# A decoder's opening re-ordered: keys bounced ahead of queries, half of the distances loaded later, fewer filler products

## The chip, the cores and the metric

The kernel runs as one program on the 8 cores of one Trainium2 chip. No core waits for another. The time is device microseconds of the slowest core. Each core computes one batch element of the result, but runs most of the first layer for all eight, because the router of the first mixture of experts has a capacity that counts the tokens of all batch elements.

## The reference, cut to what matters

Input are x (8 x 256 x 128), a context of the same shape and distances (8 x 256 x 256), all float32. Two layers follow one another. Cut to what the change touches, in the order of computation for one batch element:

```
x   = x + rnn(layernorm(x))            # gates W x + b, then a linear recurrence over 256 tokens, then Wd
q   = Wq layernorm(x);  k, v = Wk ctx, Wv ctx
s   = q k / sqrt(8)  -  |dscale| * log(dist + 1e-9)      # 16 heads of 8 features
x   = x + Wo softmax(s) v
x   = x + moe(x)                        # top 2 of 8 experts, capacity over all tokens of the batch
x   = x + gated linear attention(x)     # second layer, own element only
x   = x + mLSTM(x, ctx)                 # forget gates: log sigmoid, cumulated; a running maximum of 256 steps
x   = x + moe(x)
```

The opening computes the first three lines for the first batch elements that a core takes.

## The kernel before, in words

A core calls its own batch element slot 0 and the others slots 1 to 7. For each slot there is an `rnn(k)` (norm, turn on TensorE, 6 gate products, tanh, scan, output product), a `proj(k)` (norm, keys and values, turn, query product, cutting of keys and queries in three bfloat16 parts) and 16 units of attention, a unit being two heads of one half of the tokens. Slots overlap: each engine's program is written out by generators that yield a due time in slots, and `together` merges them by that time. So the due times set only the order of an engine's instructions, not when they run. `rnn_at(k, step)` and `proj_at(k, step)` turn a step into a due time, with `RNN_AHEAD` and `PROJ_AHEAD` as offsets for single slots; `unit_at(unit)` is unit/16. TensorE issues a unit's scores two units ahead, and the first two at the due time of unit -1.

SP issues every DMA, in the order in which they are written, and waits in that order too. In `bounce_qk(k)` the three bfloat16 parts of queries and keys go to DRAM (`bounce_q`, `bounce_k`), and when all have landed they come back with features on 72 rows, in all nine pairs of parts (`qr`, `kr`): six DMAs of 192 KB, of 24 rows of 8 KB each. The scores L905 multiply `qr` with `kr`. Before, the first slot's queries and keys were cut together (L1351 to L1361, 512 columns, on VectorE) and bounced together. The distances of all eight slots were loaded ahead of everything but x and the first weights; ScalarE took the eight logarithms (L658) in one piece between two table loads.

`rnn_pack` holds the identity, the gate weights and the output weights `wd_rnn`; `att_pack` holds all weights of the attention. `keep_clock(n)` (L818) issues n products of zeros, whose result nobody reads, into a free bank; each is two instructions of 256 columns. Such fillers stand in the opening, around the combination of the first experts, and in the second layer. `set_buffers` (POOL memsets) fills `v_pad` and other buffers once. The second layer's running maximum `umax` is spread over partitions by L1159, a product with `row`, whose operands had 4 rows. Its operands' names `mix`, `rows` and `scratch` are parts of one tile.

L1254 is the normalisation's last step, L823 the turn, L844 the gate products, L1299 to L1310 candidate, product and scan, L853 the recurrent output, L867 and L870 keys and values, L882 the queries, L1403 the biased scores with their minimum on VectorE, L694 the exponential on ScalarE, L924 the turn of the probabilities, L946 the weighing of values, L1195 and L1009 the second layer's up and down products.

## Time and profile before

| | |
|---|---|
| median of 3 runs | 351.71 us (350.17 to 351.89) |
| the profiled execution | 350.84 us |
| its span, core 6, the slowest | 349.1 us |
| spans of the eight cores | 344.5 to 349.1 us |
| TensorE, ScalarE, VectorE, POOL busy | 91%, 69%, 68%, 20% of the span |
| chain that ended last | TensorE 66%, VectorE 12%, ScalarE 8%, issue 7%, DMA 4% |

The profile is of the slowest core, core 6. Busy TensorE time includes the filler products. The page's slices (8.7 us each) show three stages: an opening of five slices in which every engine is busy a half or less of the time, the attention with TensorE and ScalarE at nine tenths or more, and the second layer, in which TensorE alone is busy. The page's row of the granted clock falls in slices 3 to 6 and again near 300 us. The reader should take the list of cores first, then the chain of waits in order of time, then the timelines of single engines in the opening.

### The profile page before, as it was taken

How to read it: one execution, taken by the hardware profiler on the slowest of the kernel's cores; microseconds unless marked ns; L12 is line 12 of the kernel's file. 1: busy time of each engine (PE TensorE's matmuls, PEld its weight loads, DVE VectorE, ACT ScalarE, POOL GpSimd, SP SyncE). 2: the span in 40 equal slices, each digit the busy share in tenths (PEclk: the TensorE clock that was granted, in tenths of full speed). 3: DMA queues.
4: the chain of work that ended last, by engine and by line, in shares of the span. 5: the costliest groups of instructions: out<-in, count | busy, mean ns of one | idle time of the engine just before them, and what ended most of it. 6: DMA issues, size and time to landing. Idle time of an engine off the chain costs nothing.

```text
span 349.1 us, 8391 instructions; the slowest of 8 cores (344.5 to 349.1 us)
## 1 busy us (share of the span) xinstructions
PE 319.0 (91%) x2825; PEld 256.4 (73%) x2825; DVE 236.4 (68%) x969; ACT 241.4 (69%) x558; POOL 69.9 (20%) x94
## 2 busy tenths in 40 slices
PE   6864598999999999999999999999988998998996
PEld 3653485787677877877877777788857786887996
DVE  4266468969989978989987987767637584344212
ACT  1573059999999899989989989988972321305451
POOL 4142231232350232214214113000000130120000
PEclk9988559999999999999999999999999999779999
DMA  7802606916717506704304304924040000000000
GB/s 179 276 26 76 155 5 159 291 49 165 186 45 166 142 3 153 171 27 124 74 3 126 74 3 116 242 82 123 0 122 3 0 0 2 0 0 2 1 3 15
DMA packets 26115, 29.57 MB, mean 85 GB/s; under 512 B 2764, under 2 KB 21460, under 8 KB 24792
## 3 DMA queue, kind: packets, MB, share of 16 engines
q1 hardware_dynamic: 26072, 29.03, 32.3%
q8 instruction: 23, 0.38, 0.5%
q14 instruction: 20, 0.16, 0.2%
HBM read 24.70 MB, written 4.33 MB: 83 GB/s over the span
## 4 chain that ended last, share of the span: by engine, by line
PE 66%; DVE 12%; ACT 8%; issue 7%; DMA 4%; POOL 1%; SPq 1%; DVEq 0%; ACTq 0%; POOLq 0%
PE bank L924 12%; PE bank L1009 8%; PE bank L946 8%; PE bank L844 6%; PE bank L905 6%; PE bank L818 6%; ACT prob L694 4%; PE bank L1195 4%; PE bank L1028 3%; DMA kr<-bounce_k 2%; PE bank L853 2%; PE bank L823 2%; DVE mix L1299 2%; ACT pT L681 1%; DVE n_rnn_xn L1254 1%
## 5 line engine op out<-in xcount | busy, mean ns | idle before, releaser
L694 ACT ACTIVATE prob<-mix,mneg 128x256 f32<-128x256 f32 x256 | 120.3, 512 | 7.5 <-DVE mneg L1403 7.2
L1403 DVE CUSTOM_DVE_ANT_0 mix<-bank,nb 128x256 f32<-128x256 f32 x256 | 97.2, 418 | 20.7 <-PE bank L905 14.9
L924 PE MATMUL bank<-rnn_pack,prob 128*128 128x128 f32 x512 | 81.2, 281 | 0.1
L681 ACT COPY pT<-bank 128x512 f32<-128x512 f32 x112 | 65.1, 581 | 4.9 <-PE bank L924 4.4
L924 PEld LDWEIGHTS bank<-rnn_pack,prob 128*128 128x128 f32 x512 | 57.5, 142 | 14.8 <-issue 11.8
L905 PE MATMUL bank<-kr,qr 72*128 72x256 bf16 x256 | 50.2, 279 | 2.2 <-DMA kr<-bounce_k 2.0
L946 PE MATMUL bank<-pT,v_pad 128*32 128x128 f32 x1024 | 41.2, 278 | 3.1 <-ACT pT L681 3.0
L946 PEld LDWEIGHTS bank<-pT,v_pad 128*32 128x32 f32 x1024 | 24.3, 109 | 18.7 <-issue 10.6
L818 PE MATMUL bank<-idle_zeros 128*128 128x256 f32 x124 | 34.1, 431 | 2.2 <-POOL phalf L517 1.3
L844 PE MATMUL bank<-n_rnn_xnT,rnn_pack 128*128 128x256 f32 x96 | 31.6, 440 | 1.8 <-ACT n_rnn_xnT L635 0.9
L905 PEld LDWEIGHTS bank<-kr,qr 72*128 72x128 bf16 x256 | 25.1, 101 | 9.8 <-DMA kr<-bounce_k 2.4
L1009 PE MATMUL bank<-w_down,hid 128*128 128x128 f32 x256 | 31.1, 275 | 0.0
L818 PEld LDWEIGHTS bank<-idle_zeros 128*128 128x128 f32 x124 | 25.9, 216 | 6.7 <-POOL phalf L517 1.3
L1009 PEld LDWEIGHTS bank<-w_down,hid 128*128 128x128 f32 x256 | 30.2, 192 | 0.4
L649 ACT ACTIVATE mix<-bank,b_rnn_half 128x256 f32<-128x256 f32 x48 | 21.0, 477 | 8.5 <-PE bank L844 8.3
L844 PEld LDWEIGHTS bank<-n_rnn_xnT,rnn_pack 128*128 128x128 f32 x96 | 18.4, 223 | 5.3 <-ACT mix L649 1.9
L800 ACT ACTIVATE hid<-bank,later_pack 128x256 f32<-128x256 f32 x32 | 13.1, 476 | 11.9 <-PE bank L1195 11.7
L1403 DVE DVE_READ_ACCUMULATOR2_ANT mneg<- 128x1 f32 x256 | 21.2, 83 | 0.0
L1681 DVE SCALAR_TENSOR_TENSOR x_e<-bank,gate,x_e 128x128 f32<-128x128 f32 x16 | 4.9, 345 | 20.2 <-PE bank L1009 20.2
L563 POOL TENSOR_TENSOR mix<-mix,qk_p 128x512 f32<-128x512 f32 x7 | 8.1, 1163 | 47.7 <-DVE qk_p L1351 47.7
L853 PE MATMUL bank<-rnn_pack,mix 128*128 128x128 f32 x64 | 9.9, 303 | 8.1 <-DVE mix L1310 8.1
L635 ACT COPY n_rnn_xnT<-bank 128x256 f32<-128x256 f32 x10 | 3.8, 380 | 19.5 <-PE bank L823 19.4
(247 smaller groups left out, 458.9 us busy)
## 6 DMA issues: line engine op xcount, KB each, us to landing
qr<-bounce_q SPq DMA_DIRECT2D x24, 192.0 KB
kr<-bounce_k SPq DMA_DIRECT2D x24, 192.0 KB
w_up<-in_w_up SPq DMA_DIRECT2D x8, 512.0 KB, 8.3
w_down<-in_w_down SPq DMA_DIRECT2D x8, 512.0 KB, 10.5
nb<-in_dist SPq DMA_DIRECT2D x8, 256.0 KB, 7.0
bounce_q<-qk_p SPq DMA_DIRECT2D x8, 192.0 KB, 2.1
bounce_k<-qk_p SPq DMA_DIRECT2D x8, 192.0 KB, 2.3
later_pack<-in_later_pack SPq DMA_DIRECT2D x1, 1028.5 KB
```

Of the source, the lines that this page charges most:

```text
L649: last = nc.scalar.activation(dst[:, e], gate_bank(k, g)[:, e * S:(e + 1) * S], ACT.Tanh, bias=b_rnn_half[:, g * EH + e:g * EH + e + 1], s ...
L681: nc.scalar.copy(pT[:, unit % PT_RING], bank[TURN + unit % 2][:]).then_inc(pT_act.sem, 1)
L694: last = nc.scalar.activation(prob[:, unit % PROB_RING, j], sc[:, unit % SC_RING, j], ACT.Exp, scale=-1.0, bias=mneg[:, k % 2, col:col + 1])
L818: nc.tensor.matmul(bank[idle][:, 0:S], idle_zeros[:, 0:P], idle_zeros[:], start=True, stop=True)
L844: last = nc.tensor.matmul(gate_bank(k, g)[:, half(e)], w_rnn[:, c * P:(c + 1) * P], n_rnn.xnT[:], start=True, stop=True)
L853: last = nc.tensor.matmul(bank[RNN][:, tok(n)], hT[:, e, tok(n)], wd_rnn[:, e], start=(e == 0), stop=(e == EH - 1))
L905: last = nc.tensor.matmul(bank[SCORE + unit % 2][:, half(j)], qr[:, k % 2, h, tok(qt)], kr[:, k % 2, h, :], start=True, stop=True)
L924: last = nc.tensor.transpose(bank[TURN + unit % 2][:, tok(NT * j + kt)], prob[:, unit % PROB_RING, j, tok(kt)], ident[:])
L946: last = nc.tensor.matmul(bank[VALUE][g * GROUP:(g + 1) * GROUP, to:to + P], window, pT[:, unit % PT_RING, tok(NT * j + kt)], start=first, ...
L1009: last = nc.tensor.matmul(to[:, tok(n)], hid[:, e % HID_RING, c, tok(n)], w_down[:, e, c], start=(c == 0), stop=(c == FC - 1))
L1195: last = nc.tensor.matmul(bank[2 * (e % 2) + c2][:, half(c)], w_up[:, e, f:f + P], n_moe.xnT[:], start=True, stop=True)
L1403: last = nc.vector.tensor_tensor_reduce(sc[:, unit % SC_RING, j], bank[SCORE + unit % 2][:, j * S:(j + 1) * S], nb[:, k, qt], 1.0, BIG, AL ...
```

## The change

Opening: an own generator `opening` on each engine takes the place of `rnn(0)` and `proj(0)`, with due times in microseconds (`open_at`), and so does the order of `rnn(1)` (`SECOND_RNN`). `RNN_PACK` loses `wd_rnn`; the key, query, value and output weights with the key and query bias go to a new `ROW_PACK`, loaded ahead of the distances. Keys are cut and bounced alone, ahead of the queries. The queries' parts go to DRAM one by one, and come back in two halves of heads, so that the first four units wait for the first half only. Distances 4 to 7 are loaded behind `rnn_y`, and the logarithms are taken in two pieces. The POOL memsets stand ahead of the first norm. The first filler (5 products) is gone, the second slot's gates use other banks and aren't chained to the tanh, and other fillers stand in the opening (4, 10 and 3 products, for 5, 5 and 2 before). `proj(1)` comes 0.24 slot later. Keys, not queries, are now the side that is stored with a repeated part (`bounce_k` has 5 parts, `bounce_q` 3). Second layer: the filler ahead of L1159 has 5 products instead of 10, those of the tail 4 and 8 instead of 5 and 9; `umax` and `row` get 128 rows, of which 4 aren't zero. Three signals of the forget gate become one. Cut to its core:

```diff
-RNN_AHEAD = (0.65, 0.10, -0.01)
-PROJ_AHEAD = (-0.05, -0.01, -0.08)
+RNN_AHEAD = (None, None, -0.01)
+PROJ_AHEAD = (None, -0.25, -0.08)
+OPENING_US, SLOT_US = 29.0, 27.0
+SECOND_RNN = {0.05: 7.6, 0.08: 7.7, 0.11: 7.8, 0.19: 10.5, 0.22: 9.7, 0.25: 11.3, 0.27: 11.8, 0.285: 12.2, 0.3: 8.9,
+              0.36: 17.0, 0.375: 17.4, 0.42: 12.7, 0.435: 13.1, 0.45: 17.9, 0.465: 18.3, 0.55: 15.4, 0.565: 15.8,
+              0.6: 19.2, 0.615: 19.6, 0.75: 22.2, 0.76: 22.7, 0.61: 23.2, 0.01: 23.9, 0.5: 24.6, 0.8: 25.7, 0.89: 26.9,
+              0.99: 17.95, 0.97: 18.9}
...
+        def open_at(us):
+            return (us - OPENING_US) / SLOT_US
...
+            def spread(dst, bounce, shift, slot, arrived, h0=0, h1=H):
+                for s in range(PARTS):
+                    rows = slice(s * PARTS * HD, (s + 1) * PARTS * HD)
+                    src = bounce[shift * s:shift * s + PARTS].rearrange("a (d h) t -> (a d) h t", h=H)
+                    sp.dma_start(dst[rows, slot, h0:h1], src[:, h0:h1]).then_inc(arrived, 16)
...
             load_x(0)
             setup_load(sp, rnn_pack[:], a["rnn_pack"], rnn_weights_in)
             load_x(1)
-            for k in range(SLOTS):
-                sp.dma_start(nb[:, k], a["dist"][k]).then_inc(dist_loaded.sem, 16)
+            setup_load(sp, row_pack[:], a["row_pack"], row_in)
             load_ctx(0)
+            setup_load(sp, wd_rnn[:], a["wd_rnn"], rnn_out_in)
+            load_dist(0)
             setup_load(sp, att_pack[:], a["att_pack"], weights_in)
             load_ctx(1)
+            sp.wait_ge(rnn_y.sem, 1)
+            load_dist(1)
+            sp.wait_ge(k_cut, PARTS)
+            k_to_dram(k_out)
+            load_ctx(2)
+            sp.wait_ge(k_out, 32)
+            spread(kr, bounce_k, 1, 0, first_qr[0])
             load_x(2)
-            load_ctx(2)
-            bounce_qk(0)
+            for part in range(PARTS):
+                sp.wait_ge(q_cut, part + 1)
+                sp.dma_start(bounce_q[part], qk_p[:, 0, part]).then_inc(q_out, 16)
+            sp.wait_ge(q_out, 16 * PARTS)
+            for i in range(2):
+                spread(qr, bounce_q, 0, 0, first_qr[i], i * H // 2, (i + 1) * H // 2)
...
             pe.wait_ge(consts_set, CONSTS)
-            keep_clock(5, VALUE)
...
+            def opening():
+                yield open_at(6.4)
+                turn(0, bank[RNN], 0)
+                yield open_at(7.3)
...
+                yield open_at(10.0)
+                keys(0)
+                values(0)
+                yield open_at(14.0)
+                rnn_output(0)
+                yield open_at(15.9)
+                nc.tensor.matmul(bank[ROUTE][:, 0:NE], center[:], w_route[:, 0], start=True, stop=True).then_inc(fold_psum, 1)
+                keep_clock(4, VALUE)
+                yield open_at(18.4)
+                turn(1, bank[PROJ], 0)
+                yield open_at(19.3)
+                nc.tensor.matmul(bank[PROJ][:, S:2 * S], w_x[:, 0], n_att.xnT[:], start=True, stop=True).then_inc(q_psum.sem, 1)
+                yield open_at(20.2)
...
+                keep_clock(10, VALUE)
+                yield open_at(24.9)
...
+                yield open_at(27.5)
+                keep_clock(3, VALUE)
...
-                    if u == 0:
-                        pe.wait_ge(qr_in.sem, qr_in.at(k, qr_in.per))
+                    if unit == 0:
+                        pe.wait_ge(first_qr[0], 32 * PARTS)
+                    elif unit == H // 4:
+                        pe.wait_ge(first_qr[1], 16 * PARTS)
+                    elif u == 0:
+                        pe.wait_ge(qr_in.sem, qr_in.at(k - 1, qr_in.per))
...
-                keep_clock(10)
+                keep_clock(5)
...
-                    nc.tensor.matmul(bank[5 + h // 2][:, half(h % 2)], row[:, h], umax, start=True, stop=True).then_inc(mb_psum.sem, 1)
+                    nc.tensor.matmul(bank[5 + h // 2][:, half(h % 2)], row[:, h], umax_t[:], start=True, stop=True).then_inc(mb_psum.sem, 1)
...
-                keep_clock(5)
+                keep_clock(4)
                 pe.wait_ge(hvar_ready.sem, 1)
-                keep_clock(9)
+                keep_clock(8)
...
+                yield open_at(6.9)
...
+                yield open_at(11.0)
...
+                yield open_at(12.0)
+                take_logs(0)
+                yield open_at(18.8)
+                turn_out(1, bank[PROJ], 0)
+                yield open_at(20.0)
...
+                yield open_at(20.5)
+                take_logs(1)
```

In VectorE's opening the cuts of the keys stand between the scan and the recurrent output's sum, the third of them behind the norm; the cuts of the queries follow the query bias, and behind them come the folded router weights and the second slot's candidate, product and scan. Slot 2's first step of `rnn` has a due time just ahead of that scan, so the scan stands behind the wait for slot 2's x. In POOL's opening `set_buffers` is first; the sum of x and the output bias, which frees x's buffer for slot 2, stands behind the second norm.

## Rows read from the trace of the kernel before

**Rows 1.** The list of cores: span and mean granted clock.

```profile
core 1: 345.8 us, clock 0.970
...
core 6: 349.1 us, clock 0.956
```

**Rows 2.** The chain that ended last, core 6: start us, us, what.

```profile
35.66 7.32 DMA kr<-bounce_k
43.02 1.04 PE bank L905 x4
```

**Rows 3.** Timeline of TensorE, core 6, opening: start us, us, line, operation, idle before.

```profile
1.26 4.63 PE L818 MATMUL bank<-idle_zeros 128*128 128x256 f32 x10 [1.26 <-POOL phalf L517]
7.98 0.66 PE L823 MATMUL bank<-rnn_pack,n_rnn_xn 128*128 128x128 f32 x2 [2.08 <-DVE n_rnn_xn L1254]
9.10 5.12 PE L844 MATMUL bank<-n_rnn_xnT,rnn_pack 128*128 128x256 f32 x12 [0.46 <-ACT n_rnn_xnT L635]
```

**Rows 4.** Timeline of VectorE, core 6, opening.

```profile
5.13 2.70 DVE L1254 TENSOR_SCALAR n_rnn_xn<-x_in,n_rnn_mv,n_rnn_rstd 128x128 f32<-128x128 f32 x2 [0.88 <-POOL n_rnn_rstd L530]
...
19.44 0.42 DVE L1313 TENSOR_TENSOR x_in<-bank,x_in 128x256 f32<-128x256 f32 x1 [1.31 <-PE bank L853]
...
22.18 0.60 DVE L1254 TENSOR_SCALAR n_rnn_xn<-x_in,n_rnn_mv,n_rnn_rstd 128x128 f32<-128x128 f32 x2 [0.31 <-POOL n_rnn_rstd L530]
...
27.66 0.43 DVE L1351 CAST qk_p<-mix 128x512 bf16<-128x512 f32 x1 [3.00 <-ACT mix L673]
...
29.31 0.69 DVE L1361 TENSOR_TENSOR qk_p<-mix,qk_p 128x512 bf16<-128x512 f32 x1
```

**Rows 5.** Timeline of POOL, core 6, opening.

```profile
5.36 1.99 POOL L523 MEMSET v_pad<- 128x2208 f32 x1
```

**Rows 6.** The tile rnn_pack, core 6: landing after issue.

```profile
DMA to landing us min/median/max: 6.4/6.4/6.4
```

**Rows 7.** Timeline of SP, core 6: DMA issues.

```profile
1.23 0.42 SPq L433 DMA_DIRECT2D rnn_pack<-in_rnn_pack  x1
...
2.17 4.80 SPq L477 DMA_DIRECT2D nb<-in_dist  x8
...
33.66 0.37 SPq L466 DMA_DIRECT2D qr<-bounce_q  x1
```

**Rows 8.** Timeline of ScalarE, core 6, opening: the logarithms.

```profile
16.41 5.01 ACT L658 ACTIVATE nb<-nb,tiny 128x512 f32<-128x512 f32 x8
```

**Rows 9.** Windows, core 6: busy us of PE, PEld, DVE, ACT, POOL; granted clock; DMA.

```profile
43.00:51.20 8.20, 8.18 (x31) 6.39 (x32) 5.09 (x24) 4.46 (x11) 2.22 (x2) 0.50 0.01 2
51.20:70.00 18.80, 16.73 (x194) 12.64 (x194) 16.17 (x76) 17.44 (x43) 4.91 (x7) 1.00 0.81 213
```

**Rows 10.** Timeline of VectorE, core 6: second cut, seventh unit.

```profile
49.64 0.42 DVE L1358 CAST qk_p<-mix 128x512 bf16<-128x512 f32 x1
...
54.65 0.42 DVE L1403 CUSTOM_DVE_ANT_0 mix<-bank,nb 128x256 f32<-128x256 f32 x1
```

**Rows 11.** Timeline of TensorE, core 6: scores of unit 16.

```profile
67.23 0.38 PE L905 MATMUL bank<-kr,qr 72*128 72x256 bf16 x2
```

**Rows 12.** Timeline of VectorE, core 6: the running maximum.

```profile
294.86 0.68 DVE L1611 TENSOR_TENSOR_SCAN mix<-u 4x256 f32<-4x256 f32 x1
```

**Rows 13.** The chain that ended last, core 6, second layer.

```profile
293.09 4.51 PE bank L818 x20
297.60 1.06 PE bank L1159 x4
```

**Rows 14.** Windows, core 6, second layer.

```profile
296.00:311.00 15.00, 15.00 (x58) 12.56 (x57) 4.62 (x16) 2.81 (x9) 3.39 (x5) 0.66 0.00 0
```

**Rows 15.** Timeline of TensorE, core 1: the first scores.

```profile
43.96 1.03 PE L905 MATMUL bank<-kr,qr 72*128 72x256 bf16 x4 [2.33 <-DMA kr<-bounce_k]
```

**Rows 16.** The chain that ended last, core 1: up products.

```profile
313.12 3.56 PE bank L1195 x16
```

**Rows 17.** The chain that ended last, core 0: up products.

```profile
313.88 5.24 PE bank L1195 x16
```

More of the change, by code:

```diff
@@ L249, in decoder @@
         rows = scratch(0, 8, S, rows=MH)
-        ig, fsum, fmin, fabs, fln, fcum, umax, mrow = (rows[:, i] for i in range(8))
+        ig, fsum, fmin, fabs, fln, fcum, _, _ = (rows[:, i] for i in range(8))
+        umax = umax_t[0:MH, :]
         u36 = sb("u36", [36, S])
@@ L623, in second_moe @@
                 inverse_root(5, 0)
-            course(rnn, proj, attention, outcome, own_route, first_moe, combine, middle, tail, second_moe)
+            course(opening, rnn, proj, attention, outcome, own_route, first_moe, combine, middle, tail, second_moe)
         @block.scalar
@@ L802, in second_moe @@
                         last.then_inc(hid_ready[1].sem, 1)
-            course(rnn, proj, attention, outcome, own_route, first_moe, combine, middle, tail, second_moe)
+            course(opening, rnn, proj, attention, outcome, own_route, first_moe, combine, middle, tail, second_moe)
         @block.tensor
@@ L874, in proj @@
+            def proj(k):
+                yield proj_at(k, 0.05)
+                pe.wait_ge(qk_sb.sem, qk_sb.at(k - 1, 2))
+                if k >= 2:
+                    pe.wait_ge(lx_ready.sem, k - 1)
+                keys(k)
+                yield proj_at(k, 0.07)
+                values(k)
                 yield proj_at(k, 0.21)
@@ L1214, in second_moe @@
                         up(e + 2)
-            course(rnn, proj, attention, outcome, own_route, first_moe, combine, middle, tail, second_moe, known_ranks)
+            course(opening, rnn, proj, attention, outcome, own_route, first_moe, combine, middle, tail, second_moe, known_ranks)
         @block.vector
@@ L1684, in second_moe @@
                     dve.wait_ge(expert_added.sem, e + 1)
-            course(rnn, proj, attention, outcome, own_route, first_moe, combine, middle, tail, second_moe)
+            course(opening, rnn, proj, attention, outcome, own_route, first_moe, combine, middle, tail, second_moe)
 def _layout(inp):
@@ L1760, in _layout @@
     ctxT = put(i["ctx_1024"].transpose(0, 2, 1))
-    alone = {k: shared[k] for k in ("row", "b_down", "gate_bias", "w_up", "w_down")}
-    rnn_pack, later_pack = pack(RNN_PACK, shared), pack(LATER_PACK, shared)
+    alone = {k: shared[k] for k in ("wd_rnn", "row", "b_down", "gate_bias", "w_up", "w_down")}
+    rnn_pack, row_pack, later_pack = pack(RNN_PACK, shared), pack(ROW_PACK, shared), pack(LATER_PACK, shared)
     cores = []
```

440 lines of the change are left out of this document (266 added, 174 removed).

## The prediction

> **What bounds the kernel now.** I read the list of cores first: the slowest is core 6, 349.1 us at a mean granted clock of 0.956, while core 1 takes 345.8 us at 0.970 [rows 1]. The chain of waits comes next. It tells one thing about the start: the attention loop, which keeps TensorE busy nearly all the time, begins only at 43.02, and the last piece ahead of it is 7.32 us of DMA, the spreading of keys and queries from DRAM to `kr` and `qr` [rows 2]. All of 0 to 43 is a ladder of short steps, each waiting for the one before. From 43 to the end of the attention the engines are full, so what the opening gains comes off the end, if the loop doesn't lose it again. Then I read the timelines of the opening by engine, the windows around 43 to 70, and the chain after 290, where filler products stand on the path.
>
> **The opening, step by step (core 6).** The first filler ran from 1.26 to 5.89, before there was work, and the first turn waited until 7.98 [rows 3]. So taking the filler away costs no time by itself. Two things delayed that turn. The normalisation L1254 took 2.70 us beside a 1.99 us POOL memset [rows 4, 5]; the same pair takes 0.60 us elsewhere [rows 4]. `set_buffers` now stands ahead of it, and should be done by about 4.2, when the variance is ready. And `rnn_pack` landed 6.4 us after its issue at 1.23, about 7.6 [rows 6, 7]; without `wd_rnn` it is 451 instead of 579 KB (902 of 1158 columns), and by that share it lands near 6.3. I put the turn at 6.5: 1.5 us gained.
>
> The 12 gate instructions took 5.12 us from 9.10 [rows 3], 0.43 each, which is near the half-speed 0.46 of the filler. I let them run at that pace again, 7.6 to 12.7, and the gates' end to the finished recurrent output, 14.22 to 19.86 [rows 3, 4], as it was: 5.6 us. The second slot's gates are now put between them on TensorE, at full speed 4 x 0.45 us plus keys and values; that fits the scan's wait within some 0.3 us. So the output is ready near 18.6, against 19.86.
>
> Norm, turn, copy, query product and bias took 7.8 us before (19.86 to 27.66 [rows 4]), with 1.2 us of the other slot's work among them and a part at the lower clock. I take 5.2 us: 23.8. The logarithms are split: four ahead of the query and four behind it, each half with its two table loads, where eight took 5.01 us [rows 8]. The first half ends near 20 and hides behind the norm. The cuts took 2.34 us for 512 columns (27.66 to 30.00) [rows 4]; the queries' alone are half as wide, 1.3 us. The queries' parts are cut at 25.1 instead of 30.0: 4.9 us.
>
> From the cuts' end to the first scores it was 13.0 us: 3.6 for the bounce (the first spread was issued at 33.66 [rows 7]), then 9.4 for six spreads issued in 2.4 us, 1.15 MB. Now a last part of 64 KB has to go (2.4 us, a little under the whole) and three spreads of half the heads, a quarter of the bytes: 0.95 to begin, 7.0/4 = 1.8 of moving, 1.4 to land, 4.2 in all. That would be 6.6 us and a start at 31.7. But SP serves all in order: behind `rnn_y` (18.2) four distance loads, half of the 4.80 us that eight took [rows 7]; two key stores; the wait for their landing, near 24.8 because a megabyte of distances is in the rings ahead; three key spreads (1.2 us of issue, and half of the 7 us on the rings); `load_x(2)`; only then the queries' parts, from 26.4 to 27.6, landing near 30. That adds 2.6 us. VectorE's second scan also waits for `load_x(2)`, and TensorE's second recurrent output, ahead of the scores in its order, for the scan: near 32.5, just hidden. I take first scores at 34.3, bounds 31.7 and 37: **-8.7 us** (-11.3 to -6).
>
> The Trainium skill (DMA: Bandwidth & Descriptors, Anatomy of one DMA) gives about 2.0 us fixed plus bytes at 436 GB/s, a fit made for the gpsimd path. By it, the last queries' part and the half spread (288 KB) would take 2.2 and 2.7 us, the start would be at 30.0, and the total 1.7 us below the lower bound of my start; the whole spread would be 4.6 us by it where the rows show 9.4, so the rows decide.
>
> **The first slot of the attention.** The attention began at half clock (1.2 of 2.4 GHz): 0.50 over 43.0 to 51.2, behind a stretch in which TensorE did little, with TensorE busy 8.18 of 8.20 us; then 1.00 [rows 9]. After the change TensorE has again nothing from about 28.5 (the ten fillers' end) to 34 but one output, so I expect half clock for some 5 us again. New in this slot are three fillers (1.4 us at full, 2.8 at half clock, from 10 instructions in 4.63 [rows 3]) and the second slot's keys, values and turn: twice two instructions of 0.46 and a turn of 0.66 [rows 3], 2.5 us at half clock, half of that at full. So 2.6 to 5.3 us more of TensorE. Against it stand 2.1 us of idle time in 51.2 to 70 [rows 9] and the shorter stretch at half clock. I take **+2.5 us** (0 to +5).
>
> **A new wait at the second slot.** `PROJ_AHEAD[1]` goes from -0.01 to -0.25, so that every step of proj(1) comes 0.24 slot later. The second cut goes from 0.24 to 0.48 slot, behind the seventh unit's reductions. Those ended at 55.0, 12.0 us after the first scores; the cut was at 49.64 before [rows 10]. From that cut POOL's subtraction, bounce and spread take 1.7 + 13.0 = 14.7 us, so the operands land 26.7 us after the first scores. Unit 16's scores went out at 67.23, 24.2 after [rows 11]. TensorE would stand 2.5 us, with turns and weighings of units 14 and 15 queued behind it, and ACT behind those. Work added ahead of the cut shifts both alike. I take **+2.5 us** (0 to +5, the upper end if the clock falls in it).
>
> **The end.** Of the ten fillers after the qk products (4.51 us for 20 instructions) five remain. The running maximum was ready at 294.86 + 0.68 = 295.5 [rows 12], but L1159 began at 297.60, with the filler's end [rows 13]. The path is the filler's, and five fewer give **-2.0 us** (the maximum then comes last). L1159 now multiplies 128 rows instead of 4, same columns, same time. On core 6 the clock was 0.66 over 296 to 311 [rows 14]; core 1, at the full clock there, needs 345.8 - 43.96 = 301.8 us from first scores to end, core 6 349.1 - 43.0 = 306.1 [rows 1, 2, 15]. The stretch begins with the four-row products. I expect full rows to keep the clock there, bounds 0 and all of the 4.2 us: I take **-4.2 us**. In the tail 14 fillers become 12. At full clock 14 take 6.3 us (by the same 4.51 for 20 instructions), and end ahead of the last norm; two fewer gain nothing there but leave 0.9 us more of idle time. Core 0 already fell there: its 16 up products took 5.24 us against core 1's 3.56 [rows 16, 17]. I expect this on the slowest core: **+1.7 us** (0 to +1.7).
>
> Sum: -8.7 + 2.5 + 2.5 - 2.0 - 4.2 + 1.7 = -8.2 us. The profiled execution took 350.84 us (1.7 around the span), 0.9 under the median of the three. 350.8 - 8.2 = 342.6, and I give 342.5 as the time.
>
> **Rivals.**
> A, the opening is as fast as its order allows (chance 0.22): SP isn't behind, first scores at 31.7, and the second slot's operands come in time. 342.6 - 2.6 - 2.5 = 337.5. For it: rings that take small and large transfers side by side. Against: the landing of 7.32 us on the chain.
> B, the gain is given back in the loop (0.20): the second slot waits 5 us, the first grows by 5: 342.6 + 5 = 347.6. For it: 26.7 against 24.2 is late already.
> C, no change within 0.5% (0.05): B, and the clock at 300 still falls (+4.2): 351.8. A change that doesn't do what it says is here too: if x(2) comes late, VectorE holds the second recurrence and the first scores wait.
> D, slower (0.03): the second slot's operands wait behind SP. The SP queue is serial; if the key store waits for all distance loads and each wait adds to the next, first scores come at 43 as before, and the added 5 us of slot 0 and the wait of 2.5 stay: with the end's -4.5, 350.8 + 5 + 2.5 - 4.5 = 353.8. It decides from first scores later than about 42, for which 7 us more of DMA than the rows show would be needed.
>
> **Numbers.** Forecast 0.50 (own range 339 to 346), A 0.22, B 0.20, C 0.05, D 0.03. The range 336 to 348.5 leaves out C, D and the edges of A and B. Over 0.5% (1.8 us, about what a measurement of this kernel can tell from no change) faster: 0.92; within: 0.05; slower: 0.03.
>
> **What would show it.** First L905 at 34.3 (A: under 32); L1254 at 0.6 us; the first turn near 6.5; the key spread issued near 25; a wait of L905 for a DMA about 24 us later; no low clock at 300; a tail with 16 up products at 5.2 us. I am wrong if the query bounce isn't what comes last before the first scores, or if slot 0 takes its 25 us or over 32.

## The result and the profile after

The changed kernel takes 347.10 us (median) against 351.46 us for the kernel before; the ratio is 0.9874, with a 95% interval of 0.9858 to 0.9890. That is 4.4 us faster where 8.2 were forecast. The profiled execution took 348.29 us, with a span of 346.6 us on its slowest core, which is now core 4 (core 6 in [rows 1]). In some executions one die (cores 0 to 3 or 4 to 7) runs at a lower clock whatever the kernel; the ratios leave those out, and of the one profile that is such an execution, that of loads_cuts_pool, only cores 0 to 3 are used.

The list of cores of the changed kernel, span and mean granted clock:

```profile
core 1: 341.2 us, clock 0.980
...
core 4: 346.6 us, clock 0.975
...
core 6: 343.9 us, clock 0.980
```

Core 6 took 5.2 us less, but core 4 stands 2.7 us behind it. A program's time is that of its slowest core, so I compare stages by the mean over the eight cores. The table takes it from ScalarE's exponentials (L694 before, L787 after). A slot has 16 units of two exponentials; "8 to 12" is from the start of the ninth unit to that of the thirteenth.

| mean of 8 cores, us | before | after |
|---|---|---|
| start to the first exponential | 44.6 | 37.6 |
| first slot, units 0 to 8 | 13.1 | 14.7 |
| units 8 to 12 | 6.0 | 9.3 |
| units 12 to 16 | 5.7 | 6.3 |
| second slot | 26.7 | 27.2 |
| the other six | 160.1 | 160.4 |
| last exponential to the end | 90.5 | 88.2 |

The opening gains 7.0 us and the first slot gives 5.5 back (24.8 to 30.3). The end gains 2.4. These are two single executions. In the runs below the start of kernels with the same code there moves by up to 1.5 us: with the old opening the first exponential comes at 44.6 to 46.1, and the new kernel's first slot takes 29.2 to 30.3 us.

Timeline of TensorE, core 6, opening, for [rows 3] (columns as there):

```profile
6.46 0.66 PE L916 MATMUL bank<-rnn_pack,n_rnn_xn 128*128 128x128 f32 x2 [6.46 <-DVE n_rnn_xn L1386]
7.58 5.31 PE L924 MATMUL bank<-n_rnn_xnT,rnn_pack 128*128 128x256 f32 x12 [0.46 <-ACT n_rnn_xnT L703]
...
33.54 2.04 PE L933 MATMUL bank<-wd_rnn,mix 128*128 128x128 f32 x8 [5.13 <-DVE mix L1513]
36.37 1.04 PE L1037 MATMUL bank<-kr,qr 72*128 72x256 bf16 x4 [0.79 <-DMA qr<-bounce_q]
37.20 2.77 PE L911 MATMUL bank<-idle_zeros 128*128 128x256 f32 x6
```

Timeline of SP, core 6, for [rows 7]:

```profile
25.89 1.38 SPq L483 DMA_DIRECT2D kr<-bounce_k  x3
27.39 0.37 SPq L471 DMA_DIRECT2D x_in<-in_x  x1
27.80 1.37 SPq L534 DMA_DIRECT2D bounce_q<-qk_p  x3
32.28 2.35 SPq L483 DMA_DIRECT2D qr<-bounce_q  x6
```

Timeline of VectorE, core 6, for [rows 4] (the normalisation, the last cut of the query, the wait for x(2)):

```profile
5.71 0.60 DVE L1386 TENSOR_SCALAR n_rnn_xn<-x_in,n_rnn_mv,n_rnn_rstd 128x128 f32<-128x128 f32 x2 [0.89 <-POOL n_rnn_rstd L585]
...
24.95 0.43 DVE L1477 TENSOR_TENSOR qk_p<-mix,qk_p 128x256 bf16<-128x256 f32 x1
...
31.73 0.49 DVE L1396 BATCH_NORM_STATS2 n_rnn_stats<-x_in 128x6 f32<-128x128 f32 x2 [4.69 <-DMA x_in<-in_x]
```

The query was cut by 25.38, its parts left at 27.80, behind the key spread and x(2), and the spread of the queries could be issued at 32.28. On its other side TensorE's recurrence L933 waited for the scan behind x(2), and then ran at half clock. The three fillers L911 took 2.77 us right behind the first scores.

What the first slot lost is in the next three fences. Timeline of POOL, core 6:

```profile
48.55 1.16 POOL L631 TENSOR_TENSOR mix<-mix,qk_p 128x512 f32<-128x512 f32 x1 [9.07 <-DVE qk_p L1545]
50.27 1.15 POOL L634 TENSOR_TENSOR qk_p<-mix,qk_p 128x512 bf16<-128x512 f32 x1 [0.55 <-DVE qk_p L1548]
51.41 1.57 POOL L637 TENSOR_SCALAR nb<-nb,dscale_abs 128x512 f32<-128x512 f32 x1
52.94 0.62 POOL L618 TENSOR_SCALAR mix<-mix 128x512 f32<-128x512 f32 x1
53.53 0.62 POOL L621 TENSOR_SCALAR mix<-mix 128x512 f32<-128x512 f32 x1
```

Timeline of VectorE, core 6:

```profile
54.27 0.69 DVE L1508 SCALAR_TENSOR_TENSOR mix<-mix 128x512 f32<-128x512 f32 x1 [2.34 <-POOL mix L621]
```

Timeline of TensorE, core 6:

```profile
56.41 1.56 PE L933 MATMUL bank<-wd_rnn,mix 128*128 128x128 f32 x8 [3.07 <-DVE mix L1513]
...
65.82 0.39 PE L1037 MATMUL bank<-kr,qr 72*128 72x256 bf16 x2 [0.39 <-DMA kr<-bounce_k]
```

POOL did the second slot's subtractions and its bias multiplication (L631, L634, L637) ahead of the third slot's gates (L618, L621). VectorE stood 2.34 us for them and TensorE 3.07 us for VectorE. TensorE's clock then fell to half, as the windows of core 6 show (columns as in [rows 9]):

```profile
56.00:61.00 5.00, 4.59 (x37) 3.65 (x38) 2.92 (x15) 2.69 (x7) 0.00 (x0) 0.66 0.77 174
61.00:66.00 5.00, 4.61 (x60) 3.44 (x58) 4.94 (x29) 5.00 (x14) 2.08 (x3) 1.00 1.00 242
```

TensorE's wait for VectorE (3.07 us here) is on all eight cores. The one I had forecast, for the second slot's operands (L1037 for `kr`), is 0.39 us here. On core 4 it is 2.5 us, and 6.8 us of half clock follow it; that makes core 4 the slowest. TensorE, core 4:

```profile
67.30 0.61 PE L1037 MATMUL bank<-kr,qr 72*128 72x256 bf16 x2 [2.52 <-DMA kr<-bounce_k]
```

At the end, the four products now start with the maximum, at 293.90, and not with the fillers' end. Core 6 was at 0.66 over 296 to 311 [rows 14] and has 0.95 now, but the half clock comes later, in the norm ahead of the last expert layer. TensorE, core 6:

```profile
293.90 1.10 PE L1291 MATMUL bank<-umax_t,row 128*128 128x256 f32 x4 [0.24 <-DVE umax_t L1780]
...
300.52 5.74 PE L911 MATMUL bank<-idle_zeros 128*128 128x256 f32 x24
307.89 0.44 PE L916 MATMUL bank<-rnn_pack,n_moe_xn 128*128 128x128 f32 x2 [1.63 <-DVE n_moe_xn L1386]
308.79 0.61 PE L1316 MATMUL bank<-att_pack,n_moe_xnT 128*128 128x8 f32 x4 [0.46 <-ACT n_moe_xnT L703]
309.25 5.39 PE L1327 MATMUL bank<-n_moe_xnT,w_up 128*128 128x256 f32 x16
```

The sixteen up products took 5.39 us (3.56 at the full clock [rows 16]). Five of eight cores show half clock there, between 307 and 314; two show it near 301, where it costs nothing now (87.1 us from the last exponential to the end, as on core 4, which has none).

### The profile page after: what moved, and what is told of

It is laid out like the page before. It is cut to its first block, busy times and chain, and to the rows that moved or that the text cites. A ratio compares the mean times of both kernels' runs of the same rounds, so it can differ in the third digit from the quotient of the medians.

```text
span 346.6 us, 8399 instructions; the slowest of 8 cores (341.2 to 346.6 us)
## 1 busy us (share of the span) xinstructions
PE 311.4 (90%) x2821; PEld 250.9 (72%) x2821; DVE 233.9 (68%) x973; ACT 244.4 (71%) x560; POOL 69.6 (20%) x95
## 4 chain that ended last, share of the span: by engine, by line
PE 60%; DVE 12%; DMA 9%; issue 8%; ACT 7%; SPq 2%; POOL 1%; DVEq 0%; POOLq 0%; ACTq 0%
PE bank L1056 12%; PE bank L1141 8%; PE bank L1078 7%; PE bank L1037 5%; PE bank L924 5%; PE bank L1327 4%; ACT prob L787 4%; DMA kr<-bounce_k 3%; PE bank L1160 3%; DMA bounce_k<-qk_p 2%; PE bank L911 2%; DVE mix L1572 2%; PE bank L916 2%; PE bank L933 2%; DVE mix L1413 1%
## 5 line engine op out<-in xcount | busy, mean ns | idle before, releaser
L787 ACT ACTIVATE prob<-mix,mneg 128x256 f32<-128x256 f32 x256 | 120.4, 510 | 15.2 <-DVE mneg L1572 15.1
L1056 PE MATMUL bank<-rnn_pack,prob 128*128 128x128 f32 x512 | 82.6, 285 | 0.1
L1056 PEld LDWEIGHTS bank<-rnn_pack,prob 128*128 128x128 f32 x512 | 58.8, 144 | 15.3 <-issue 12.4
L1037 PE MATMUL bank<-kr,qr 72*128 72x256 bf16 x256 | 50.6, 280 | 3.4 <-DMA kr<-bounce_k 2.5
L1078 PE MATMUL bank<-pT,v_pad 128*32 128x128 f32 x1024 | 42.1, 283 | 3.1 <-ACT pT L774 2.9
L1037 PEld LDWEIGHTS bank<-kr,qr 72*128 72x128 bf16 x256 | 24.9, 101 | 10.6 <-DMA kr<-bounce_k 2.8
L911 PE MATMUL bank<-idle_zeros 128*128 128x256 f32 x120 | 29.9, 398 | 1.0 <-ACT y_exp L834 1.0
L924 PE MATMUL bank<-n_rnn_xnT,rnn_pack 128*128 128x256 f32 x96 | 29.4, 418 | 1.1 <-ACT n_rnn_xnT L703 1.1
L911 PEld LDWEIGHTS bank<-idle_zeros 128*128 128x128 f32 x120 | 22.8, 197 | 4.6 <-ACT y_exp L834 1.1
L893 ACT ACTIVATE hid<-bank,later_pack 128x256 f32<-128x256 f32 x32 | 13.1, 476 | 11.9 <-PE bank L1327 11.7
L924 PEld LDWEIGHTS bank<-n_rnn_xnT,rnn_pack 128*128 128x128 f32 x96 | 17.6, 211 | 3.4 <-ACT n_rnn_xnT L703 1.7
L631 POOL TENSOR_TENSOR mix<-mix,qk_p 128x512 f32<-128x512 f32 x7 | 8.1, 1163 | 54.9 <-DVE qk_p L1545 54.9
L933 PE MATMUL bank<-wd_rnn,mix 128*128 128x128 f32 x64 | 10.0, 304 | 10.0 <-DVE mix L1513 9.7
```

Of the source, the lines that this page charges most:

```text
L787: last = nc.scalar.activation(prob[:, unit % PROB_RING, j], sc[:, unit % SC_RING, j], ACT.Exp, scale=-1.0, bias=mneg[:, k % 2, col:col + 1])
L911: nc.tensor.matmul(bank[idle][:, 0:S], idle_zeros[:, 0:P], idle_zeros[:], start=True, stop=True)
L924: ins = nc.tensor.matmul(gate_bank(k, g)[:, half(e)], w_rnn[:, c * P:(c + 1) * P], n_rnn.xnT[:], start=True, stop=True)
L933: last = nc.tensor.matmul(bank[RNN][:, tok(n)], hT[:, e, tok(n)], wd_rnn[:, e], start=(e == 0), stop=(e == EH - 1))
L1037: last = nc.tensor.matmul(bank[SCORE + unit % 2][:, half(j)], qr[:, k % 2, h, tok(qt)], kr[:, k % 2, h, :], start=True, stop=True)
L1056: last = nc.tensor.transpose(bank[TURN + unit % 2][:, tok(NT * j + kt)], prob[:, unit % PROB_RING, j, tok(kt)], ident[:])
```

## The experiments

Ratios are to the kernel before on the same chip, each with its 95% interval. Stage times are means over the eight cores of the profiled execution.

### The end

**late_only**: kernel before with the late changes alone (but for the three signals of the forget gate that become one).

```
-        row = sb("row", [MH, MH, P])
+        row = sb("row", [P, MH, P])
+        umax_t = sb("umax_t", [P, S])
-                keep_clock(10)
+                keep_clock(5)
-                keep_clock(5)
+                keep_clock(4)
-                keep_clock(9)
+                keep_clock(8)
```

> The kernel before with the changes near the end alone (128-row operands for the four products behind the running maximum, fillers 5, 4 and 8 for 10, 5 and 9); its opening is untouched. My theory: the new kernel's last 2 to 3 us come from here and the rest, some 2 us, from the opening. On core 6 the last exponential to the end was 92.3 us before and 87.1 in the new kernel; on most cores 90.6 to 88.7. So this alone gives -2.0 (five fillers) on every core, and -2 more on the cores whose clock fell near 300, less 1.7 where it falls in the tail: 351.5 - 2.5 = 349 us, ratio 0.993. Rival: the end gave nothing that the opening's earlier finish didn't need, and the clock at 300 depends on what ran earlier: 351.5, ratio 1.000. Other rival: the end gives the 4.5 us of the prediction: 347, ratio 0.987, and the opening gives nothing.

Measured: 0.9964 (0.9939 to 0.9988), 1.3 us (0.4 to 2.1). The theory had 2.5, its rivals 0 and 4.5. So the end gives 1.3 us on the slowest core. The other 3.1 are put down to the opening by subtraction; the opening alone was not run. **fill_only** (fillers alone) and **rows_only** (128 rows alone) part the two.

```
 fill_only, against the kernel before
-                keep_clock(10)
+                keep_clock(5)
-                keep_clock(5)
+                keep_clock(4)
-                keep_clock(9)
+                keep_clock(8)
 rows_only, against the kernel before
-        row = sb("row", [MH, MH, P])
+        row = sb("row", [P, MH, P])
+        umax_t = sb("umax_t", [P, S])
```

> The kernel before with fewer fillers near the end alone (5, 4 and 8), and the four-row products as they were; against late_only (the same and 128-row products, ratio 0.9964) it parts the two late changes. Theory 1 (the rows kept the clock, the fillers gave their time): the stretches of half clock at 299 to 310 that three or four cores of the kernel before show are there again, on the slowest core 6.8 us and more, and the gain is 0 to 1 us: ratio 0.998 to 1.000. Theory 2 (the rows did nothing; the half clock behind 300 falls on a core or not by what the fillers leave idle): as late_only, 0.996, with half clock on most cores at 300 or at 310 and some of 6.8 us.

> The kernel before with 128-row operands for the four products behind the running maximum alone, and the fillers as they were (10, 5 and 9). Theory 1 (the rows act on the clock near 300 by themselves, and the fall that comes later at 310 takes it back on the slowest core): no core has more than 3.4 us of half clock between 296 and 306, some have 3.4 to 6.8 at 310 to 319, and the last exponential to the end is 88.9 to 92 on each: ratio 0.998 to 1.000. Theory 2 (the rows do nothing): stretches of 10.2 us at 298 to 310 on two or three cores, as in the kernel before, ratio 1.000.

Measured: fill_only 0.9958 (0.9931 to 0.9985), rows_only 0.9975 (0.9949 to 1.0001). In fill_only cores 1, 3 and 4 have 10.2 us of half clock from 298 to 301 on, like cores 3 and 6 of the kernel before. In both kernels with 128 rows and the old opening no core has over 3.4 us of it in that stretch. So near 300 the rows do what I expected of them. But half clock comes in the next layer: in rows_only for 3.4 us on six cores between 312 and 319, in late_only for 6.8 us on four. It does so without the rows too: in fill_only for 6.8 us on cores 2, 6 and 7, from 310 to 312 on. Windows of core 6 of late_only:

```profile
296.00:311.00 15.00, 12.61 (x67) 9.97 (x66) 7.56 (x26) 3.03 (x10) 4.08 (x6) 1.00 0.00 0
311.00:318.00 7.00, 6.80 (x18) 5.64 (x19) 2.56 (x13) 3.74 (x9) 0.00 (x0) 0.52 0.00 0
```

From the last exponential to the end such a core needs 90.4 us, one without half clock 87.0. In rows_only it is 90.4 us on the six cores and 88.7 on the one core without half clock; in the kernel before it was 92.3 at worst. So the rows take away one place where the clock falls and leave the other, which then sets the slowest core, and both changes together give no more than the fillers alone.

**tail_back** and **tail_more**: the new kernel with the tail fillers of before, and with three more behind the last head's products.

```
 tail_back
-                keep_clock(4)
+                keep_clock(5)
-                keep_clock(8)
+                keep_clock(9)
 tail_more
-                keep_clock(8)
+                keep_clock(11)
```

> The new kernel with the two tail fillers as they were (5 and 9 instructions for 4 and 8). Theory: the clock at 310 falls on five of eight cores because TensorE is idle 0.9 us longer there; the sixteen up products take 5.2 us on those cores and 3.56 on the others. With the fillers back they take 3.56 on all of them: last exponential to end 87.1 on each core, and -1.0 to -1.7 us on the slowest: 345.7, ratio to the kernel before 0.983. Rival: the fall does not come from the two instructions, and the tail is the same: 347.1, ratio 0.9874, with the longer fillers hidden ahead of the last norm.

> The new kernel with 11 fillers for 8 behind the last head's products (15 instead of 12 there, 1.4 us more at full clock), which end at 307.7 instead of 306.3 on core 6, just ahead of the turn that waits for the norm at 307.9. Theory (the half clock at 307 to 314 comes from TensorE's idle time there, 1.63 us ahead of the turn): no half clock there on most cores, sixteen up products in 3.7 us on each, last exponential to end 87.1 instead of 88.7: 347.1 - 1.5 = 345.6, ratio 0.983. Rival (it comes from what the engine does before, or whatever it does): as tail_back, which had two more of them and the fall on seven cores: 0.987. Second rival: on a core that comes there at half clock the fillers take twice their time and stand on the path: slower by 1 to 2 us.

Measured: tail_back 0.9869 (0.9843 to 0.9895), the half clock on seven cores, 88.5 us to the end. So the two fillers that the change takes out there are not its cause; that theory fell. tail_more 0.9852 (0.9807 to 0.9896), and no core has it at 306 to 314. Timelines of TensorE, core 6, first of tail_back, then of tail_more:

```profile
307.61 0.44 PE L916 MATMUL bank<-rnn_pack,n_moe_xn 128*128 128x128 f32 x2 [1.08 <-DVE n_moe_xn L1386]
...
308.98 5.39 PE L1327 MATMUL bank<-n_moe_xnT,w_up 128*128 128x256 f32 x16
```

```profile
306.85 0.44 PE L916 MATMUL bank<-rnn_pack,n_moe_xn 128*128 128x128 f32 x2 [0.34 <-DVE n_moe_xn L1386]
307.75 0.61 PE L1316 MATMUL bank<-att_pack,n_moe_xnT 128*128 128x8 f32 x4 [0.46 <-ACT n_moe_xnT L703]
308.22 3.70 PE L1327 MATMUL bank<-n_moe_xnT,w_up 128*128 128x256 f32 x16
```

The idle time ahead of the turn is 1.63 us in the new kernel, 1.08 in tail_back, 0.34 in tail_more, and with the last alone the up products ran at full clock. The single cores say the same: over the three kernels 14 cores stood for 1.08 us or more ahead of the turn and 12 of them fell to half clock there; 10 stood for less than 0.4 us and none fell. In tail_more the end took 87.1 us on five cores and 87.9 on the three that come to the fillers at half clock (near 302), where these stand on the path. The ratio's interval overlaps the new kernel's.

### The first slot

**pool_bias_later** and **cuts_pool**: POOL's bias multiplication behind the third slot's gates; and with it the second slot's cuts 0.1 slot earlier.

```
 pool_bias_later
-                yield proj_at(k, 0.63)
+                yield proj_at(k, 0.85 if k == 1 else 0.63)
 cuts_pool, besides
         def proj_at(k, step):
+            if k == 1 and step in (0.44, 0.55, 0.56):
+                step -= 0.1
```

> The new kernel with one step moved: POOL's bias multiplication for the second slot (1.57 us) comes behind the two multiplications for the third slot's recurrence, instead of ahead. Theory 1 (POOL's order costs the first slot): TensorE's stand of 3.08 us for the third recurrent output shrinks to 1.5 us or less, and the half clock that follows it (3.4 us at 1.2 GHz, 1.7 us of loss) goes: first scores to the second slot's scores 1.5 to 3.5 us shorter, 347.1 - 2.5 = 344.6, ratio 0.980. Theory 2 (the second slot's operands limit that slot): the operands land when they do, 26.7 us behind the first scores, and TensorE waits for them instead, 347.1 +- 0.5, ratio 0.987, with a wait of 2 us and more of L1037 for a DMA.

> The kernel of the run before it (POOL's bias multiplication for the second slot behind the third slot's recurrence) and besides the cuts of the second slot's operands, their subtraction and stores 0.1 slot (2.5 us) earlier. Theory 1: POOL's order is the cost; the earlier cuts put their 1.15 us subtraction ahead of the third slot's multiplications with more room, so it is as the run before or up to 1 us better, 344.0, ratio 0.979. Theory 2: the landing of the operands is the cost; only this one is faster than the new kernel, by up to 2.5 us: 344.6, and the run before is not.

Measured: 0.9888 (0.9849 to 0.9927) and 0.9869 (0.9826 to 0.9912); neither can be told from the new kernel, in whole. But units 8 to 12 took 7.4 and 6.0 us against 9.3 (6.0 is what they took before), so POOL's order is what costs there. What it gave back comes four units later: units 12 to 16 took 7.9 and 7.7 us against 6.3, and the second slot 28.1 and 28.4 against 27.2. Timeline of TensorE, core 6, cuts_pool:

```profile
54.84 1.13 PE L935 MATMUL bank<-wd_rnn,mix 128*128 128x128 f32 x8 [0.76 <-DVE mix L1515]
...
65.51 0.39 PE L1039 MATMUL bank<-kr,qr 72*128 72x256 bf16 x2 [3.14 <-DMA kr<-bounce_k]
```

This wait is 1.9 to 3.4 us on all eight cores. The two waits stand one behind the other, and each hides the other. A candidate for what makes the second one long stands in SP's queue, right behind the spread: 2.6 MB of later weights.

**loads_wait** and **loads_cuts_pool**: SP holds these loads until the operands have landed; alone, and with the edits of cuts_pool.

```
             bounce_qk(1)
+            sp.wait_ge(qr_in.sem, qr_in.at(0, qr_in.per))
             experts_in(0, 0)
```

> The new kernel, but SP waits for the second slot's operands to land before it issues the loads that stand behind them in its queue (w_up, w_down, later_pack, row, ctx_tok: some 2.6 MB). In the run in which POOL's order and the cuts were mended, unit 12's exponential came up to 3.7 us earlier than in the new kernel, but unit 16's came at the same time: TensorE waited 4.7 to 6.5 us for kr. Its spread, issued at 54.6 to 55.7, landed near 64 to 67, where the same spread in the opening, with nothing behind it, lands in 4 to 5.5 us. Theory (contention): these loads share the rings with the spread and double its time. With them held back it lands in 6 us, 3 to 4 us sooner; in this kernel alone the POOL wait then stands last, so only what the new kernel waits for kr goes (0.2 to 2.5 us, and on the cores where it came the half clock behind it): 347.1 - 1 = 346, ratio 0.984. Rival: the spread is slow by itself (three transfers of 72-row parts, six of them): no change, 0.9874.

> The same hold of the loads, with the second slot's cuts 0.1 slot earlier and POOL's bias multiplication behind the third slot's recurrence. Theory (the wait of the first slot has two heads, POOL's order and the landing of kr under contention; each alone hides the other): now both are gone, the second slot's exponential comes 26 to 27 us after the first (29.4 to 30.5 in the new kernel, 24.5 to 25.4 before), no half clock in 60 to 75: 347.1 - 3.5 = 343.6, ratio 0.977. Rival: kr still lands behind 64, and the ratio stays near that of the two edits without the hold (0.987).

The 4.7 to 6.5 us named for loads_wait add the wait of the weight load to that of the product, which pass at the same time; the wait is the 1.9 to 3.4 us above. The 10.4 us named for spread_loads_wait below are counted twice in the same way.

Measured: 0.9906 (0.9862 to 0.9950) and 0.9958 (0.9924 to 0.9993). The second is slower than the new kernel; the first can't be told from it. In the second the two waits shrank (units 8 to 12 in 6.3 us, 12 to 16 in 6.0), but the first slot took 28.5 us, not the 26 to 27 of the theory, and held loads are loads that come later. Behind the next slot's operands stands a megabyte of weights too, and core 3 of both kernels has 10.2 us of half clock from 91 to 92 on. Timeline of TensorE, core 3, loads_wait, third slot:

```profile
94.12 0.61 PE L1038 MATMUL bank<-kr,qr 72*128 72x256 bf16 x2 [3.15 <-DMA kr<-bounce_k]
```

The slowest core decides: in loads_cuts_pool the mean core took 342.6 us and the slowest 347.9, on the mean of the compared executions; in the new kernel 343.1 and 345.2.

**spread_loads** and **spread_loads_wait**: all edits together (those of cuts_pool, no_filler3 and sp_order), each quarter of the experts a slot later; in the second SP also waits for each landing.

```
             bounce_qk(1)
+            sp.wait_ge(qr_in.sem, qr_in.at(0, qr_in.per))
-            experts_in(0, 0)
-                if k - 1 < EXPERT_LOADS:
-                    experts_in(0, k - 1)
+                if k - 2 < EXPERT_LOADS:
+                    sp.wait_ge(qr_in.sem, qr_in.at(k - 1, qr_in.per))
+                    experts_in(0, k - 2)
```

(spread_loads has it without the two waits.)

> The new kernel with the edits that mended something each put together: no three fillers behind the first scores, the queries' parts ahead of the key spread in SP's queue, the second slot's cuts 0.1 slot earlier, POOL's bias multiplication behind the third slot's recurrence; and every quarter of the experts' weights (1 MB) is issued a slot later, so that behind the second slot's operands stand 1.6 MB of loads for 2.6 MB. Theory (the path of the first slot is POOL's order, then the landing of kr under these loads, and the loads are hidden anyway): first exponential near 36.6, the units 8 to 12 in 6.0 us (9.3 in the new kernel), the second slot's exponential 27 us after the first (30.0): 347.1 - 4 = 343, ratio 0.976. Rival (the landing of kr stays near 29 us after the first scores, whatever is ahead of it): as no_filler3 alone, 345.7, ratio 0.984. Third: the weights come too late for the first expert layer, and the end is longer.

> The same as spread_loads, and SP also waits for the landing of each slot's operands before it issues what stands behind them. With the whole 2.6 MB held back (loads_wait) the half clock went from slot 1 to slot 2 on core 3, where TensorE then waited 10.4 us in all for kr, and the ratio was 0.991 against 0.987. Theory (that came from the weights, which met the third slot's operands in the rings): with them a slot later the wait does no harm, and kr lands in 6 to 8 us in each slot: 0.5 to 1 us better than spread_loads, ratio 0.974. Rival (SP, held back, comes late with x_in and the next slot's operands): slower than spread_loads, by 2 us and more, with half clock in slot 1 or 2 on some cores.

Measured: 0.9847 (0.9794 to 0.9899) and 0.9823 (0.9771 to 0.9876). The intervals overlap; the stages don't: units 12 to 16 took 8.7 and 6.3 us, the second slot 28.7 and 27.3, the first slot in all 29.3 and 27.0 (30.3 in the new kernel, 24.8 before). SP, core 5, spread_loads, and TensorE's wait:

```profile
55.05 1.34 SPq L485 DMA_DIRECT2D kr<-bounce_k  x3
56.44 0.41 SPq L461 DMA_DIRECT2D later_pack<-in_later_pack  x1
```

```profile
65.30 0.61 PE L1035 MATMUL bank<-kr,qr 72*128 72x256 bf16 x2 [3.76 <-DMA kr<-bounce_k]
```

The same core in spread_loads_wait, where SP's next issue marks the landing:

```profile
53.07 1.34 SPq L485 DMA_DIRECT2D kr<-bounce_k  x3
61.43 0.36 SPq L461 DMA_DIRECT2D later_pack<-in_later_pack  x1
```

```profile
61.46 0.39 PE L1037 MATMUL bank<-kr,qr 72*128 72x256 bf16 x2 [1.25 <-DMA kr<-bounce_k]
```

From the first issue of `kr` to its landing: 10.2 us with loads behind it and 8.4 without; on the mean of the eight cores 9.8 (9.0 to 10.3) and 8.4 (7.8 to 8.8). A load issued later does slow a spread that is under way, by 1.4 us here, not by the 3 to 4 us of the expectation. The size is less sure than the direction: in cuts_pool, with 2.6 MB behind it, the mean is 9.4 us (8.9 to 10.0), and in best_tail below, where the loads are held too, 8.6 (8.0 to 9.8).

### The start

**no_filler3**, **sp_order**, **no3_sp**: no three fillers behind the first scores; another order of SP's queue; both.

```
 no_filler3
-                yield open_at(27.5)
-                keep_clock(3, VALUE)
 sp_order
-            sp.wait_ge(rnn_y.sem, 1)
-            load_dist(1)
-
             sp.wait_ge(k_cut, PARTS)
             k_to_dram(k_out)
+            sp.wait_ge(rnn_y.sem, 1)
+            load_dist(1)
             load_ctx(2)
-            sp.wait_ge(k_out, 32)
-            spread(kr, bounce_k, 1, 0, first_qr[0])
             load_x(2)
             for part in range(PARTS):
                 sp.wait_ge(q_cut, part + 1)
                 sp.dma_start(bounce_q[part], qk_p[:, 0, part]).then_inc(q_out, 16)
+            sp.wait_ge(k_out, 32)
+            spread(kr, bounce_k, 1, 0, first_qr[0])
```

> The new kernel without the three fillers behind the first scores (2.77 us at half clock on core 4, 36.1 to 38.9). Theory: they stand on the path, as the second unit's scores come behind them: the first slot is 1.5 to 2.7 us shorter up to its eighth unit, but the third slot's recurrence and the landing of kr, which follow from the cuts, shift with it, so that all of it is kept: 345, ratio 0.981. Rival 1: they keep TensorE busy while it waits for the clock, and without them the half clock lasts as much longer: 347.1, ratio 0.987. Rival 2: TensorE waits for the biased scores there anyway, so that nothing is gained.

> The new kernel with SP's queue in the opening in another order: the key store ahead of the second half of the distances, and the queries' parts ahead of the wait for the key store and the key spread. In the new kernel the queries' parts, cut by 25.0, are issued at 27.4 to 28.8 and land at 31.9, and the first scores come at 35.3 (core 4). Theory (the order of SP's queue costs the start): parts issued 1.5 to 2 us sooner, first scores at 33.5; the second slot's operands come after the first scores by a fixed time, so the gain stays: 347.1 - 1.7 = 345.4, ratio 0.982. Rival: the first scores wait for the second recurrence, which waits for x_in (landed at 31.3), or for the key spread, which now comes behind: 35.3 again, 347.1, ratio 0.987.

> Of the five edits the two that stand alone: no three fillers behind the first scores, and the queries' parts ahead of the key spread in SP's queue. One gave 0.9839, the other 0.9861, against 0.9874 of the new kernel. If they add up: first exponential at 36.6, 29.2 us to the second slot's: 347.1 - 1.4 - 0.8 = 344.9, ratio 0.981. If the landing of kr takes back what the earlier start gives: as no_filler3, 345.7, ratio 0.984.

Measured: 0.9839 (0.9808 to 0.9870), 0.9861 (0.9830 to 0.9893), 0.9858 (0.9793 to 0.9923). All three intervals overlap the new kernel's. Without the fillers the first slot took 29.3 us for 30.3, 13.7 of it up to unit 8 for 14.7, and the half clock there lasted 10.2 us on every core, where it lasted 6.8 on six of eight. But tail_back, which has the fillers and the new kernel's opening, took 29.2 and 13.8 (tail_more 29.8 and 14.7). So what the fillers cost lies between nothing and 1.0 us and isn't settled. In sp_order the first exponential comes at 36.4 for 37.6, less than the 1.7 us expected; over all profiles it comes at 36.4 to 37.5 with this order and at 37.5 to 38.1 without it, some 0.8 us on their means. The sum of the two edits is not settled by no3_sp, whose interval holds both; its profiled execution has 341.1 us on the mean core against 343.7.

**best_tail**: spread_loads_wait with tail_more's `keep_clock(11)`.

> spread_loads_wait (0.9823: no three fillers, query parts ahead of the key spread, earlier cuts, POOL's bias multiplication later, weights a slot later, loads behind each landing) with the longer tail filler of tail_more. Slot 0 took 27.0 us on the mean of the cores there, against 30.3 in the new kernel and 24.8 before. If the longer tail filler keeps the clock: mean of the cores 1.2 us less, ratio 0.978. If not: 0.982.

Measured: 343.92 us (median), 0.9771 (0.9727 to 0.9816), better than both kernels: 7.3 us under the kernel before on the same chip. The list of its cores:

```profile
core 0: 336.9 us, clock 0.990
core 1: 336.3 us, clock 0.990
...
core 6: 342.0 us, clock 0.980
```

The last exponential to the end is 87.0 to 87.9 us on all cores. The slowest core still waits 2.0 us for `kr` in the first slot.

## Why the prediction was wrong

Against the forecast of -8.2 us stand -4.4. By late_only, -1.3 of them are the end's (forecast -4.5) and, by subtraction, -3.1 the opening's with the first slots (forecast -3.7). **The step that failed is the end's: "I expect full rows to keep the clock there ... I take -4.2 us".** I priced one stretch of half clock at the difference of two cores, and took it that with this stretch gone the end runs at full clock but for 1.7 us. rows_only and fill_only show otherwise: the rows remove the long stretch near 300, and the slowest core then has its half clock in the norm ahead of the last layer. That fall comes also with the old tail fillers and also with the old rows, and in late_only it costs up to 3.4 us. Alone the rows measured -0.9 us (-1.8 to 0) for the forecast -4.2. The fillers alone, those of the tail with them, measured -1.5, where -2.0 and +1.7 stand together for -0.3; both changes together -1.3. The price was too high as well: core 6 took 4.2 us more than core 1 from the first scores to the end, but only 3.3 of them behind the last exponential (92.3 against 88.9). The other 0.8 were in the first slot, where no row could help.

The +1.7 for the tail came out in size on five of eight cores of the new kernel (88.8 against 87.1 us), though not on its slowest. Its reason, the two fillers fewer, did not: tail_back has them again and fell on seven.

The two profiles share the miss out less one-sidedly: on the mean core the end gave 2.4 us and everything ahead of it 0.7. They are single executions, and the kernel before has the earliest start of the four profiles with the old opening (44.6, against 45.1 to 46.1). By either count the end fell short by 2 us or more.

**The opening up to the query's cut: right.** Forecast, then measured on core 6: turn 6.5, 6.46; normalisation 0.6, 0.60, with the memset over by 3.4; gates 7.6 to 12.7, 7.58 to 12.89; output 18.6, 18.52; cuts 25.1, 25.38. The 2.70 us of [rows 4] were the 1.99 us memset [rows 5] and 0.6 of work. The Trainium skill (SBUF — State Buffer, SBUF: two separate sides) has GpSimd and, in some of its modes, VectorE take one shared port pair under an exclusive lock that holds for a whole instruction. The trace agrees: 2.70 less 0.60 is 2.10, about the memset's time.

**First scores at 34.3: 36.37 on core 6,** within the bounds to 37. The queries' parts were issued at 27.80 and not at 26.4, and landed 3.1 us behind the last of them, at 32.28, where I had 30 (2.4 us). The last spread, 4.1 us, is as forecast (4.2). So of the 2.1 us that the start is late, 1.4 are SP's later issue and 0.7 the parts' longer landing. The other order of SP's queue gives back some 0.8 of them. By the Trainium skill's figure that the prediction cites (DMA: Bandwidth & Descriptors, Anatomy of one DMA) the last spread was to take 2.7 us and the start to be at 30.0; the trace disagrees, with 4.1 us and 36.37.

**The first slot +2.5 and the new wait +2.5: the sum came out, at 4.4 to 5.5, by another route, and that is luck.** I had looked for who waits for the second slot's operands and forecast TensorE's wait at unit 16. What stood first was POOL's own order: proj(1)'s steps 0.24 slot later lay ahead of the third slot's gates, 3.3 us in units 8 to 12, which I did not price. It delayed unit 16 so much that the operands were hardly waited for. Only with it gone does the forecast wait appear, with 1.9 to 3.4 us (forecast 2.5). The fillers' part, between nothing and 1.0 us, is open.

**The rivals.** The time fell nearest to B (347.6), but not for B's reason: B has 10 us given back in the first two slots, where the profiles have 4.4 to 5.5 in the first and 0.5 in the second. A is excluded: first scores at 31.7 appear on no core. D's point, first scores later than 42, wasn't reached.

**Still open:** why late_only has 6.8 us of half clock in the tail of four cores and the new kernel 3.4, with the same code there; whether the longer filler of tail_more keeps the clock by the idle time that it fills or by the work that it adds; how the 4.4 us divide between the opening and the end; and how much of the 8.4 us of `kr` is the other cores' traffic, which wasn't tried.

## What to carry to other kernels

When a step of an engine's queue is moved, list what lies behind it on every engine that the step touches, and price the next consumer of each, also the helper engine's: here moving POOL's 1.57 us behind the next slot's gates gave back 1.9 of the 3.3 us that units 8 to 12 had lost. Two waits in a row hide each other, so an edit that mends one shows little in the time; look at the stage, and mend both. When an edit removes a stretch of half clock, look for the next idle place behind it, and judge by the slowest core. Compare a stage of one profile also with other kernels that have the same code there: here such kernels differ by 1.1 us in the first slot.

## What I had not expected of the hardware

Loads issued behind a spread slow it: `kr` landed 9.8 us after its first issue with 1.6 MB behind it and 8.4 us without (means of eight cores; other runs have 9.4 with 2.6 MB and 8.6 without). Half clock in the second layer comes near 300 or near 310, on some cores and not on others, and its length differs between kernels that differ only far from it (6.8 us in late_only, 3.4 in the new kernel). Filling the idle time ahead of the turn from 1.63 to 0.34 us removed the later one on all eight cores, while with 1.08 us seven of them still showed it.
